# Projecting only the chosen rows by Wo, with accumulating DMAs into x, and one batch's Fourier half inside the next batch

**Profiler page.** One profiled execution on the slowest core, in us unless ns is written; L12 is line 12 of the kernel. 1 busy time (PEld: TensorE's weight loads), 2 busy tenths in 40 slices (PEclk: granted clock), 3 DMA queues, 4 the chain that ended last, 5 costly groups with the idle time before them and its releaser, 6 DMA issues.

```text
span 2878.7 us, 45564 instructions
## 1 busy us (share of the span) xinstructions
PE 2752.3 (96%) x15040; PEld 2279.3 (79%) x15040; DVE 1885.6 (66%) x3678; ACT 1137.6 (40%) x1983; POOL 1129.8 (39%) x1376
## 2 busy tenths in 40 slices
PE   7999999999999999999999999999999999999999
PEld 6878788787887878788787887878878787887877
DVE  3575765757667585765757657586665857657575
ACT  3343342434424343343433424344343433434343
POOL 2144351543615344251443605435152443514425
PEclk9999999999999999999999999999999999999999
DMA  5203012020211202112030111202112020120201
GB/s 160 75 2 98 24 59 61 19 91 13 70 50 38 83 2 94 28 48 72 2 105 17 63 57 39 76 9 79 42 37 83 2 97 24 56 65 11 83 13 59
DMA packets 145866, 151.64 MB, mean 53 GB/s; under 512 B 23039, under 2 KB 93695, under 8 KB 145639
## 3 DMA queue, kind: packets, MB, share of 16 engines
q1 hardware_dynamic: 141063, 145.64, 15.9%
q0 software_dynamic: 4576, 2.96, 0.6%
HBM read 79.97 MB, written 68.58 MB: 52 GB/s over the span
## 4 chain that ended last, share of the span: by engine, by line
PE 79%; DVE 13%; issue 4%; DMA 2%; POOL 1%; ACT 1%; SPq 0%; DVEq 0%; POOLq 0%; ACTq 0%
PE dense L825 47%; PE turn L835 6%; PE score L933 6%; PE score L1047 5%; DVE prob L1338 4%; PE score L825 3%; DVE k_pairs L1311 3%; PE dense L1023 3%; PE turn L1011 3%; PE score L1001 2%; DVE negmax L1327 2%; PE dense L1035 2%; DMA qg<-q_rows,qidx 1%; DVE delta L1351 1%; POOL qg L562 1%
## 5 line engine op out<-in xcount | busy, mean ns | idle before, releaser
L571 POOL TENSOR_SCALAR onehot<-cst,idxc 97x1024 fp32r<-97x1024 f16 x128 | 375.1, 2938 | 243.9 <-PE dense L1035 243.9
L825 PE MATMUL dense<-xT,w_q 128*128 128x512 f32 x1536 | 380.2, 398 | 6.5 <-DVE v_x L1420 5.8
L825 PE MATMUL dense<-w_g,x2T 128*128 128x512 f32 x1536 | 381.1, 397 | 0.0
L562 POOL DMA_INDIRECT qg<-q_rows,qidx x128 | 125.2, 978 | 605.2 <-DVE qidx L1318 570.3
L825 PE MATMUL dense<-w_v,xT 128*128 128x512 f32 x1536 | 357.3, 392 | 0.0
L825 PEld LDWEIGHTS dense<-w_v,xT 128*128 128x128 f32 x1536 | 286.0, 188 | 58.9
L825 PEld LDWEIGHTS dense<-xT,w_q 128*128 128x128 f32 x1536 | 280.2, 188 | 65.1 <-issue 10.2
L825 PEld LDWEIGHTS dense<-w_g,x2T 128*128 128x128 f32 x1536 | 280.2, 188 | 53.7
L1274 DVE TENSOR_REDUCE mval<-score 128x8 f32<-128x360 f32 x256 | 136.1, 532 | 262.4 <-PE score L933 262.4
L825 PE MATMUL dense<-xT,w_k 128*128 128x512 f32 x1152 | 301.1, 414 | 1.1
L514 POOL TENSOR_SCALAR vep<-mv 128x1 f32<-128x1 f32 (+1 forms) x262 | 50.4, 192 | 608.5 <-DVE mv L1139 592.8
(11 more groups left out here) (127 smaller groups left out, 4907.7 us busy)
## 6 DMA issues: line engine op xcount, KB each, us to landing
stage<-in_x SPq DMA_DIRECT2D x128, 256.0 KB, 3.5
q_rows<-q_phase SPq DMA_DIRECT2D x128, 256.0 KB, 2.3
v_x<-in_x SPq DMA_DIRECT2D x128, 256.0 KB, 4.4
out<-v_x SPq DMA_DIRECT2D x128, 256.0 KB, 2.0
qg<-q_rows,qidx POOLq DMA_INDIRECT x128, 2.4
k_samples<-scratch SPq DMA_DIRECT2D x6, 240.0 KB, 4.3
ks<-k_samples SPq DMA_DIRECT2D x16, 90.0 KB, 2.5
before_loop<-in_trig SPq DMA_DIRECT2D x2, 516.0 KB, 5.1
```

The lines of the kernel that those rows point to most:

```text
L562: pool.indirect_dma_start(qg[0:HU, p, :], None, q_rows[:, :], bass.IndirectOffsetOnAxis(ap=qidx[0:HU, p:p + 1], axis=0)).then_inc(q_gather ...
L571: pool.tensor_scalar(oh[0:KR, p % 4, :], cst16[0:KR, 0:L], idxc[0:KR, p:p + 1], None, ALU.is_equal).then_inc(oh_ready, 1)
L825: m = mm(dst, l, r, start=(n == 0), stop=(n == len(todo) - 1))
```

**Starting point.**

| | us |
|---|---|
| median of 3 runs | 2882.65 (2880.17 to 2882.83) |
| profiled execution, its span | 2878.7 |
| TensorE (PE) busy | 2752.3 (96%) |
| VectorE (DVE) busy | 1885.6 (66%) |
| ScalarE (ACT) busy | 1137.6 (40%) |
| GpSimd (POOL) busy | 1129.8 (39%) |

**Computes.**

```python
x = x + attn(layernorm(x));  x = x + fourier(layernorm(x))

# attn
Q, K, V = x @ Wq.T + bq, x @ Wk.T + bk, x @ Wv.T + bv          # heads split off
scores = einsum('bhld,bhud->bhlu', Q, K[:, :, idx_k, :]) * scale
M = scores.max(-1) - scores.mean(-1)
_, top_idx = top_k(M, u)
Q_top = take_along_axis(Q, top_idx[..., None], axis=2)
ctx_top = softmax(einsum('bhud,bhld->bhul', Q_top, K) * scale) @ V
ctx = broadcast_to(V.mean(axis=2, keepdims=True), ...)
ctx = ctx.at[bidx, hidx, top_idx].set(ctx_top)
return ctx.transpose(0, 2, 1, 3).reshape(Bv, Lv, H * dk) @ Wo.T + bo

# fourier
return real(ifft(fft(x) @ w)) + bias
```

**Change tried.** The one-hot matrix, `scatter`, `o_part` and `o_proj` are gone. `pv` now gives the context rows transposed (V stationary, the transposed weights moving). Each pair's 90 rows are multiplied by the 64 rows of Wo that belong to its heads (`project_rows`, three fp32r passes), copied to SBUF by ScalarE and added by GpSimd to a copy of x in HBM (`x1_rows`) with one accumulating indirect DMA per head; each of these waits for the one before. The mean context is projected once per batch as one row (`mean_row`), which GpSimd adds to each tile. The second half of a batch (last pair, loading x1, second layernorm, Fourier product, output) is done within the next batch: two Fourier products beside the Q and V projections, its VectorE work between the top-k rounds. The last batch's half follows the loop. Half of the next batch's x is transposed within the attention loop, half at the next batch's start. `x2T` goes from two buffers to one.

```diff
 # tensor
+            def pv(i, p, u):
+                e = p % 2
...
+                for t in range(LT):
+                    m = mm(u.bank[64 * e:64 * e + 64, 0:HU + 2], v_rows[:, t, p * 2 * DK:(p + 1) * 2 * DK],
+                           pT[:, p % 2, t, 0:HU + 2], start=(t == 0), stop=(t == LT - 1))
+            def project_rows(i, p, u):
+                g, r_ = p // 2, slice(64 * (p % 2), 64 * (p % 2) + 64)
+                pe.wait_ge(*u.free)
+                pe.wait_ge(delta_ready, i * NP_ + (p + 1))
+                for n, (a, b) in enumerate(((HI, HI), (HI, LO), (LO, HI))):
+                    m = mm(u.bank[0:HU, :], delta[r_, g % 2, a, :], W["o"][r_, b, g, :], start=(n == 0), stop=(n == 2))
...
+            def mean_row(j):
+                todo = [(a, b, g) for g in range(CT) for a, b in ((HI, HI), (HI, LO), (LO, HI))]
+                for n, (a, b, g) in enumerate(todo):
+                    m = mm(score[:, 3, :], v_mean_r[:, a, g:g + 1].broadcast_to([P, P]), W["o"][:, b, g, :],
...
 # tensor, order in a batch
                 q_proj(0)
+                if not first:
+                    pv(i - 1, LAST_P, Dn("left pv"))
+                x_turn(4), x_turn(5)
+                q_proj(1)
+                if not first:
+                    project_rows(i - 1, LAST_P, Dn("left r"))
+                    mean_row(i - 1)
+                q_use(0), x_turn(6), q_proj(2), q_use(1), x_turn(7), q_proj(3), q_use(2), q_proj(4), q_use(3)
+                q_proj(5), q_use(4), q_proj(6), q_use(5)
+                left_x2(0)
+                q_proj(7), q_use(6)
+                left_x2(1), left_f(0)
                 q_use(7)
...
                 for t in range(1, LT):
+                    left_x2(t + 1), left_f(t)
                     v_proj(t)
...
                 for p in range(NP_):
                     if p + 1 < NP_:
                         qk(p + 1)
                     if p + 3 < NP_:
                         qt_turn(p + 3)
-                    if p < 4:
-                        k_proj(4 + p)
-                    if p == NP_ - 1:
-                        o_part(1, (0, 1))
+                    for n in KEYS_AT.get(p, ()):          # {0: (4,), 1: (5,), 3: (6,), 4: (7,)}
+                        k_proj(n)
                     if p >= 1:
-                        pv(p - 1)
-                    if p in SCATTER_AT:
-                        scatter(SCATTER_AT[p])
-                    if p == NP_ - 2:
-                        o_part(0, (0, 1))
+                        pv(i, p - 1, Dn("pv", p - 1))
+                    if p >= 2:
+                        project_rows(i, p - 2, Dn("r", p - 2))
                     p_turn(p)
-                o_part(2, (0, 1)), o_part(3, (0, 1))
...
                     if not last:
+                        for n in NEXT_AT.get(p, ()):      # {5: (0,), 6: (1,), 7: (2, 3)}
+                            next_turn(n)
+                project_rows(i, NP_ - 2, Dn("r", NP_ - 2))
 # vector
+            def delta_of(i, p, u):
+                blocks = [(slice(64 * e + 32 * a, 64 * e + 32 * a + 32), slice(a * U, (a + 1) * U)) for a in range(2)]
+                dve.wait_ge(dense_full, u.full_at)
+                for r_, c_ in blocks:
+                    m = v.tensor_copy(delta[r_, s, HI, c_], u.bank[r_, c_])
+                m.then_inc(delta_hi, 1)
+                v.tensor_copy(v_mean[64 * e:64 * e + 64, g:g + 1], u.bank[64 * e:64 * e + 64, HU:HU + 1])
+                dve.wait_ge(delta_hi, i * NP_ + (p + 1))
+                for r_, c_ in blocks:
+                    m = v.tensor_tensor(delta[r_, s, LO, c_], u.bank[r_, c_], delta[r_, s, HI, c_].bitcast(F32), ALU.subtract)
...
                 for p in range(1, NP_):
                     if p + 1 < NP_:
                         row_max(p + 1)
...
-                    if p >= 4:
-                        delta_of(p - 1)
-                    elif p >= 2:
-                        delta_of(p - 2)
+                    delta_of(i, p - 1, Dn("pv", p - 1))
                     weights(p)
 # gpsimd
+            def scatter(i, p):
+                pool.wait_ge(o_rows_ready, i * NP_ + (p + 1))
+                for a in range(2):
+                    h = 2 * p + a
+                    if h:
+                        pool.wait_ge(scattered, i * 16 * H + 16 * h)
+                    standing(pool)
+                    pool.indirect_dma_start(x1_rows[:, :], bass.IndirectOffsetOnAxis(ap=sidx2[0:U, h:h + 1], axis=0),
+                                            o_rows[a * U:(a + 1) * U, p % 2, :], None,
+                                            compute_op=ALU.add).then_inc(scattered, 16)
...
+                    if p >= 2:
+                        scatter(i, p - 2)
+                next_rstd(4), next_rstd(5)
+                scatter(i, NP_ - 2)
 # scalar
+            def o_rows_out(i, p, key, at, part):
+                act.wait_ge(dense_full, dense_use(key, at, part).full_at)
+                if p >= 2:
+                    act.wait_ge(scattered, i * 16 * H + 32 * (p - 1))
+                nc.scalar.activation(o_rows[0:HU, p % 2, :], dense[DENSE.bank(key, part)][0:HU, :], ACT.Copy)...
 # sync
+                sp.dma_start(x1_rows[bass.ds(i * L, L), :].rearrange("(p t) d -> p (t d)", p=P),
+                             x[i].rearrange("(p t) d -> p (t d)", p=P)).then_inc(base_in, 16)
```

More of the change, by code:

```diff
@@ L323, in build @@
                 part.sort(key=lambda item: ("st", "km", "s").index(item[0]))
[L324 to L325 removed]
+        for n in range(4):
+            (AFTER[4], AFTER[5], MIDDLE[6], AFTER[6])[n].append(("x", n))
         FIRST = [k for both in zip(MIDDLE, AFTER) for part in both for k in part]
@@ L328, in build @@
         FT = len(FIRST_TURNS)
[L329 to L335, removed]
+        assert NS % 2 == 0 and FT % 2 == 0 and FIRST_TURNS[-2:] == [("x", 2), ("x", 3)]
@@ new lines, in build, with __init__, at, bank @@
+        class Ring:
+            def __init__(self, before, first, middle, last, end):
+                self.orders = {"first": first, "middle": middle, "last": last, "end": end}
+                self.places = {k: {key: n for n, key in enumerate(o)} for k, o in self.orders.items()}
+                self.before, self.nf, self.nm, self.nl = before, len(first), len(middle), len(last)
+                assert not any(len(o) % 2 for o in (first, middle, last)) and before % 2 == 0
+            def at(self, key, i, part):
+                n = self.places[part][key]
+                if part == "first":
+                    return self.before + n
+                if part == "end":
+                    return self.before + self.nf + (B - 2) * self.nm + self.nl + n
+                return i * self.nm + (self.before + self.nf - self.nm + n)
+            def bank(self, key, part):
+                return self.places[part][key] % 2
+            def two_before(self, key, part):
+                n = self.places[part][key]
+                return self.orders[part][n - 2] if n >= 2 else None
@@ new lines, in build, with part_of, c1 @@
+        END_TURNS = [("x2", t) for t in range(LT)]
+        END_DENSE = [("left pv",), ("left r",)] + [("f", t) for t in range(LT)]
+        TURNS = Ring(FT, turn_order(True, False), turn_order(False, False), turn_order(False, True), END_TURNS)
+        DENSE = Ring(NS, dense_order(True), dense_order(False), dense_order(False), END_DENSE)
+        def part_of(first, last):
+            return "first" if first else "last" if last else "middle"
+        def c1(i, n):
+            return i * LT + (NS + n)
@@ L360, in __init__, with turn_use @@
                 self.bank, self.free, self.full, self.full_at = bank, free, full, full_at
[L362 to L367, removed]
+        def turn_use(key, i, part):
+            prev = TURNS.two_before(key, part)
+            n = TURNS.places[part][key]
+            if prev:
+                free = taken_of("t", prev, i)
+            elif part == "end":
+                free = taken_of("t", ("p", LAST_P, n), LAST)
+            else:
+                free = taken_of("t", ("x", 2 + n), i)
+            return Use(turn[TURNS.bank(key, part)], free, turn_full, TURNS.at(key, i, part) + 1)
         def first_turn(*key):
@@ L444, in _ @@
             weight(2, wv)
-            for n in range(6):
+            for n in range(4):
                 first_tile(n)
             weight(3, wo)
-            first_tile(6), first_tile(7)
             for k in range(NS):
@@ L452, in _, with x1_load, out_store, outputs @@
             sp.dma_start(ks[:, :, :], k_samples[:, :, 0:U]).then_inc(ks_in, 16)
-            def batch(i, last):
+            for n in range(4, LT):
+                first_tile(n)
+            def x1_load(j, t):
+                sp.dma_start(x1[:, t % 4, :], x1_rows[bass.ds(j * L + t * P, P), :]).then_inc(x1_in[t % 4], 16)
+            def out_store(j, t):
+                sp.wait_ge(out_ready, j * LT + (t + 1))
+                sp.dma_start(out[j, t * P:(t + 1) * P, :], x1[:, t % 4, :]).then_inc(out_stored[t % 4], 16)
```

(200 more changed lines are left out.)

713 lines of the change are left out of this document (315 added, 398 removed).

**Effect.** The edit cost 16.4% of the run time.

| | before | after |
|---|---|---|
| median, us | 2882.43 | 3357.89 (3338.79 to 3362.48, 4 runs) |
| ratio, 95% interval | | 1.164 (1.161 to 1.167): slower |
| profiled execution, its span, us | 2878.7 | 3360.7 |
| TensorE busy / standing still, us | 2752.3 / 126.4 | 2720.8 / 639.9 |
| mean granted TensorE clock, share of full speed | 0.989 | 0.871 |

The account below looks back on a forecast made before the run. TensorE was taken to set the pace, one batch every 174.0 us, so removed matmul time counts unless a wait replaces it. 2883 - 96 (6 x 16) + 15 gave about 2800 us, range 2690 to 2910; faster 0.76, slower 0.20.

Parts of the forecast that it names:

- 6 us a batch less: Whole batch: gain near 8 us after loop waits, less 2 us for the Fourier half, 6 x 16 = 96 us.
- 2 us for the Fourier half's chain: Second half of a batch: its load, store and normalization chain takes 2 us off each batch's gain.
- nothing for the clock: TensorE's granted clock: the forecast's sum has no term for matmuls slowed by it.
- Work removed and added, 21.5 us a batch saved: TensorE: 32.2 us of Wo and one-hot matmuls (30 counted) go, about 8.7 us of projections come; P·V keeps its length.
- 14.7 us of waiting in the attention loop: TensorE waits behind VectorE's context rows and weights: about 2 us six times, 2.7 once; 1.4 was there before.
- The adds as the strongest way to slower: GpSimd's reciprocals behind eleven serial adds: at 6 us each, 66 us where 50 are free, 16 a batch, near 3030.
- 15 us for the last Fourier half: After the loop: the last batch's Fourier half, alone with one x2T buffer, costs about 15 us more.

**Why the prediction was wrong.**

The change is 475 us slower because the order of the other engines' work now stands in TensorE's path: the matmuls that had bridged their latencies are gone, and the second half's loads and the adds stand ahead of what TensorE needs next. It stands still 514 us longer, and it runs at half its clock behind many of these standstills, an estimated 285 us more. The 317 us of matmul work that it saves are real and do not outweigh it. The cause was tried by taking the waits away. With the accumulating DMAs left out the kernel took 3209 us, with VectorE's order in the attention loop changed 3198, with both 2961, and with the loads for the Fourier half issued earlier and the last half reordered as well 2799 us, under the 2882 of before. All but the second of these leave out the adds and so a part of the work. With idle matmuls in the waits the kernel with all its work took 3247 us, which shows that the low clock costs time in itself, beside the standing still.

The sum forecast 6 us a batch less; it became 27.2 us more (201.2 against 174.0). Two terms of it failed, both far too small: 2 us for the Fourier half's chain, where 17.7 us of waits were measured, and nothing for the clock, where slowed matmuls cost about 17 us. Term by term:

- *Work removed and added, 21.5 us a batch saved.* Nearly right. The removed groups took about 30.2 us; a matmul of a row projection takes 0.31 us rather than 0.24, so that the gain is some 19.8 us. The P·V product with its operands swapped kept its length, as forecast: 1.48 us against 1.50.
- *14.7 us of waiting in the attention loop.* Right in size (15.6 us a batch: 7.6 for weights, 7.2 for keys, 0.8 for ScalarE's copies), but half of it, by luck, has another reason than I gave. The projections of pairs 1 and 2 wait 3.5 and 3.7 us since their PSUM bank last held keys that VectorE reads late. I had followed data from engine to engine, and not the turn of the banks. (The 1.22 us that I gave for VectorE's weights of a pair is a mean drawn up by a few long ones; the median is 0.75 us in both kernels.)
- *2 us a batch for the Fourier half's chain of load, store and normalization.* TensorE waits 7.3 us at that half's entry, since the load of x1 is issued behind the fifth store of Q rows and the first transposes can start only 10.2 us after it. It waits 10.4 us more at the batch's start (4.9 + 5.5), where ScalarE and GpSimd stand behind the adds. With the loads issued three stores earlier and the adds left out, the first of these waits fell from 115.3 us over the run to 7.1.
- *The adds as the strongest way to slower, if one takes 6 us, so that eleven take 66 us where 50 are free.* The mechanism was right and the price of one add too high, but the 66 us came about all the same. An add starts about 4.3 us after the one before. The copy of x[i] stretches one of them by 8 us, and the chain twice waits some 5 us beyond that step for ScalarE's next rows; so the adds ahead of the reciprocals, which are twelve and not eleven, took 66.9 us in the batch looked at. Without the adds 149 us are saved, and with the copy moved alone 102.
- *15 us for the last Fourier half.* It took 72 us more (124.1 against 52.3): 25.8 us of waiting for the last adds, the loads and the normalization, and four waits near 8 us, because VectorE takes the statistics of a tile that is not yet loaded ahead of the operand that TensorE waits for.
- *The clock.* It was not in the sum at all. The profile of before held the hint: after the one long wait in its attention loop, 3.41 us, twelve key matmuls took 4.34 us, part of them at a granted clock of 0.50, and the next twelve 3.02. On TensorE's timeline of the kernel before:

```profile
1045.58 0.84 PE L1011 MATMUL turn<-cst,prob 90*128 90x90 f32 x8 [3.41 <-DVE prob L1338]
...
1047.45 4.34 PE L825 MATMUL dense<-xT,w_k 128*128 128x512 f32 x12
...
1054.81 3.02 PE L825 MATMUL dense<-xT,w_k 128*128 128x512 f32 x12
```

In the changed kernel the mean granted clock is 0.871 against 0.989. With idle matmuls put into the waits, and the order of the work kept, it rose to 0.958 and the time fell by 110 us.

The Trainium skill, page "TensorE: Matmul & The Clock Gate", Part 1: The HAM clock gate, says that the default state is throttled and that activity releases the throttle. By that rule a kernel with fewer matmuls and more gaps loses time twice, and the trace agrees: in the changed kernel twelve matmuls take 2.97 us in an unbroken run at a granted clock of 1.00, and 4.89 us soon after a wait of 5.29 us, where it is 0.50 to 0.60.

The Trainium skill's page "DMA: Bandwidth & Descriptors", Anatomy of one DMA — SWDGE (gpsimd) path, gives for a DMA issued by GpSimd about 2.0 us and the bytes over 436 GB/s. For 45 rows of 2 KB that is an estimate of 2.2 us; the adds of this kernel land 3.5 us after their issue in the median, so the measurement, which decides, is 1.3 us longer.

What stays open: how much of the 285 us of slow matmuls would come back by itself if the standstill went. The idle matmuls returned 206 us of matmul time and 110 us of the whole. In the fastest trial, without the adds but with the same 13584 matmuls, the standstill fell by 380 us (639.9 to 260.4) and the busy time with it by 182 (2720.8 to 2539.1). How much of the adds' cost is their chain and how much their traffic in HBM was not separated either, except for the copy.

**What to carry to other kernels.**

Work that a dominant engine does while others answer is not free to remove: before taking it out, write down for each place where it stood which wait it covered, and price that wait together with the slow matmuls behind it. Where work moves across a loop's boundary, read the order of every engine's list, the banks' turn included: here moving one call on VectorE behind two others was worth 160 us, a copy's place in a queue 102 us, and loads issued three stores later than they could be cost some 140 us (measured without the adds). Causes that hide one another are worth more together than their single trials add up to (149 and 160 us alone, 397 together), so try them together before a theory is dropped.

**What the runs showed of the hardware.**

- In this kernel an accumulating indirect DMA of 45 rows of 2 KB holds GpSimd 1.41 us, lands in 3.5 us (median), and in a chain comes about every 4.3 us; beside a 2 MB copy from HBM to HBM one took 12 us from start to start.
- 1572 idle matmuls, put into waits, made this kernel 3.3% faster (3357.9 to 3247.3 us): the mean granted clock rose from 0.871 to 0.958.
- VectorE's weights of a pair, the same 90x1024 operation, take 1221 ns on average in the kernel before and 774 in the changed one, with a median of 749 in both. In the kernel before single ones took up to 3.86 us; one of 3.78 us, at 1041.75 us, ran while GpSimd built one-hot rows, an operation that the change removes. That the one is the cause of the other was not tried.
